# Expert routing in a four-stage transformer block: work on an expert moved nearer to its search, narrower counts, ranks by one running sum, another layout for the second bias

## The edit

- The counts are accumulated by 8 matmuls of 120 columns in place of 4 of 240, so the fold on VectorE reads 120 columns.
- Keys above the high limit are set to 65535 in `low_of`, so the low passes count against the constant 1024, and the separate count of higher keys goes.
- The rank of a token comes from one running sum over three matmuls that accumulate in one place (`ones`, `before`, and `minus_before` shifted by a tile), with the number of sure tokens added to the first column; the slot list uses the same form. Slot numbers are parted into high and low by rounding in f32.
- The pieces of an expert on TensorE stand one to two passes earlier in its turn, and the first half of its second product is done in the same turn; the windows on VectorE are packed earlier too.
- GpSimd splits the second bias in tiles of 128 x 8, in layer 0 only, and the parts go through DRAM into three partitions.
- In turn 7 each half of a scatter is issued ahead of a gather.

```diff
-    SPAN = TILES // 4
+    SPAN = TILES // 8
...
-                for row in (0, 32, 64):
-                    sp.dma_start(b2_raw[row:row + 1, :, :], d["L0_ffn_b2"].rearrange("(a e) n -> a e n", a=1)).then_inc(b2_loaded, 16)
+                if layer == 0:
+                    sp.dma_start(b2_raw[:], d["L0_ffn_b2"].rearrange("e (a j) -> (e a) j", j=E)).then_inc(b2_loaded, 16)
+                    sp.wait_ge(b2_step, SPLITS)
+                    for part in range(3):
+                        sp.dma_start(b2_parts[part, :].rearrange("(a j) -> a j", j=E), b2_split[:, part, :]).then_inc(b2_stored, 16)
+                    sp.wait_ge(b2_stored, 16 * 3)
+                sp.dma_start(b2_rows[:], b2_parts.rearrange("a (e n) -> a e n", n=D)).then_inc(b2_back, 16)
...
-                        link(dve.tensor_tensor_scan(upto[:], ones_f[:], p_list[:, TILES:2 * TILES], 0.0, ALU.mult, ALU.add))
-                        link(dve.tensor_tensor(order[:], upto[:], p_list[:, 0:TILES], ALU.add))
-                        link(dve.scalar_tensor_tensor(slot[:], order[:], 1.0, chosen[par][:], ALU.add, ALU.mult))
+                        link(dve.tensor_tensor_scan(order[:], ones_f[:, 0:TILES], p_list[:, 0:TILES], 0.0, ALU.mult, ALU.add))
+                        link(dve.scalar_tensor_tensor(slot[:], order[:], 0.5 - LOW / 2, chosen[par][:], ALU.add, ALU.mult))
 
                     def parts():
-                        link(dve.tensor_scalar(slot_i[:], slot[:], -1.0, None, ALU.add))
-                        dve.tensor_scalar(low[:], slot_i[:], LOW - 1, None, ALU.bitwise_and).then_inc(lv, 1)
-                        done[0] += 1
-                        link(dve.tensor_scalar(high[:], slot_i[:], 6, None, ALU.arith_shift_right))
-
-                    def narrow():
-                        dve.tensor_copy(low_b[:], low[:]).then_inc(lv, 1)
-                        done[0] += 1
-                        link(dve.tensor_copy(high_b[:], high[:]))
+                        link(dve.tensor_scalar(rounded[:], slot[:], ROUND_64, None, ALU.add))
+                        link(dve.tensor_scalar(high_b[:], rounded[:], -ROUND_64, None, ALU.add))
+                        link(dve.scalar_tensor_tensor(low_b[:], slot[:], LOW / 2 - 0.5, high_b[:], ALU.add, ALU.subtract))
...
+                            if l != lists[0]:
+                                add_back(e - 3, 1)
+                            slots, parts, tiles_are, tiles, lane_chunk, copy_parts, result = listing(l, l % 2)
+                            slots(), parts()
+                            if l == lists[0]:
+                                add_back(e - 3, 0)
+                            tiles_are(), tiles()
                             for c in range(CHUNKS // 2):
                                 lane_chunk(c)
-                            add_back(e - 3, l - lists[0])
                             copy_parts(), result()
                         return
                     windows = [[] for _ in range(PASSES)]
                     if lists:
-                        slots, parts, narrow, tiles_are, tiles, lane_chunk, copy_parts, result = listing(lists[0], 1 - par)
+                        slots, parts, tiles_are, tiles, lane_chunk, copy_parts, result = listing(lists[0], 1 - par)
                         chunks = [lambda c=c: lane_chunk(c) for c in range(CHUNKS // 2)]
-                        windows = [[slots], [parts, narrow], [tiles_are, chunks[0]], [tiles], [chunks[1]], chunks[2:4], [copy_parts], [result]]
+                        windows = [[slots, parts], [tiles_are, chunks[0]], [tiles], chunks[1:3], [chunks[3]], [copy_parts], [result], []]
                     if e >= 3:
-                        windows[4].append(lambda: add_back(e - 3, 0))
-                        windows[6].append(lambda: add_back(e - 3, 1))
+                        windows[2].append(lambda: add_back(e - 3, 0))
+                        windows[4].append(lambda: add_back(e - 3, 1))
...
-                            dve.wait_ge(tops_counted, e + 1)
-                            link(dve.tensor_reduce(ahead[:], p_rank[:, 3 * TILES:4 * TILES], AX.X, ALU.add))
-                            link(dve.tensor_scalar(wanted[:], ahead[:], -1.0, float(CAP), ALU.mult, ALU.add))
...
-                            dve.tensor_scalar(higher[:], high_of[:], high_limit[:, 0:1], None, ALU.is_gt).then_inc(topped, 1)
-                            link(dve.scalar_tensor_tensor(low_of[:], high_of[:], high_limit[:, 0:1], low_key, ALU.is_equal, ALU.mult))
+                            note(dve.tensor_scalar(higher[:], high_of[:], high_limit[:, 0:1], None, ALU.is_gt))
+                            link(dve.scalar_tensor_tensor(level_key[:], high_of[:], high_limit[:, 0:1], low_key, ALU.is_equal, ALU.mult))
+                            link(dve.scalar_tensor_tensor(low_of[:], higher[:], 65535.0, level_key[:], ALU.mult, ALU.add))
                     dve.scalar_tensor_tensor(equal[:], low_key, low_limit[:, 0:1], level[:], ALU.is_equal, ALU.mult).then_inc(marked, 1)
-                    link(dve.scalar_tensor_tensor(above[:], low_of[:], low_limit[:, 0:1], higher[:], ALU.is_gt, ALU.add))
+                    link(dve.scalar_tensor_tensor(above[:], low_of[:], low_limit[:, 0:1], higher[:], ALU.is_gt, ALU.max,
+                                                  accum_out=sure[:]))
...
-                    link(dve.tensor_reduce(sure[:], p_rank[:, 2 * TILES:3 * TILES], AX.X, ALU.add))
-                    link(dve.tensor_scalar(need[:], sure[:], -1.0, float(CAP), ALU.mult, ALU.add))
-                    link(dve.tensor_tensor_scan(total[:], ones_f[:], p_rank[:, TILES:2 * TILES], 0.0, ALU.mult, ALU.add))
-                    link(dve.tensor_tensor(rank[:], total[:], p_rank[:, 0:TILES], ALU.add))
-
-                    link(dve.scalar_tensor_tensor(within[:], rank[:], need[:, 0:1], equal[:], ALU.is_lt, ALU.mult))
+                    link(dve.tensor_tensor_scan(rank[:], ones_f[:, 0:TILES], p_rank[:, 0:TILES], 0.0, ALU.mult, ALU.add))
+
+                    link(dve.scalar_tensor_tensor(within[:], rank[:], float(CAP), equal[:], ALU.is_lt, ALU.mult))
...
-                        pe.matmul(p_list[:, 0:TILES], before[:], chosen[lpar][:], start=True, stop=True)
-                        pe.matmul(p_list[:, TILES:2 * TILES], ones[:], chosen[lpar][:], start=True, stop=True).then_inc(chosen_ranked, 1)
+                        pe.matmul(p_list[:, 0:TILES], ones[:], chosen[lpar][:], start=True, stop=False)
+                        pe.matmul(p_list[:, 0:TILES], before[:], chosen[lpar][:], start=False, stop=False)
+                        pe.matmul(p_list[:, 1:TILES], minus_before[:], chosen[lpar][:, 0:TILES - 1], start=False, stop=True).then_inc(chosen_ranked, 1)
...
+                    turned = [lambda h=h: turn_rows(h) for h in range(2)] if compute else []
+                    ups = [lambda m=m: up(m) for m in range(8)] if compute else []
+                    downs = [lambda t=t: down(t) for t in range(SLOTS)] if compute else []
+                    late = [lambda t=t: down(t, c - 1, 1 - par) for t in range(4, SLOTS)] if rest else []
                     if compute:
-                        pieces = [[], [], [], [lambda: turn_rows(0)], [lambda: turn_rows(1)], [lambda: up(0)], [lambda: up(1)],
-                                  [lambda: up(2), lambda: up(3)], [lambda: up(4), lambda: up(5)], [lambda: up(6), lambda: up(7)]]
-                    if rest:
-                        late = [lambda t=t: down(t, c - 1, 1 - par) for t in range(SLOTS)]
-                        for n, some in enumerate((late[0:2], late[2:4], late[4:6], late[6:7], late[7:8])):
-                            pieces[n] = some + pieces[n]
+                        pieces = [late[0:2], late[2:4], turned, ups[0:1], ups[1:2], ups[2:4], ups[4:6], ups[6:8], downs[0:2], downs[2:4]]
+                    if isinstance(e, int) and e >= E:
+                        pieces[0:3] = [late[0:1], turned[0:1] + late[1:2], turned[1:2] + late[2:4]]
                     if isinstance(e, int) and e == E + 1:
-                        pieces.append([lambda t=t: down(t) for t in range(SLOTS)])
+                        pieces.append(downs[4:8])
                     if not seek:
 
                         for n, piece in enumerate(sum(pieces, [])):
-                            if lists and n == 4:
+                            if lists and n == 6:
                                 for q in range(CHUNKS // 2):
                                     list_chunk(E - 2, q)
+                            if lists and n == 7:
                                 list_fold(E - 2)
-                            if lists and n == 5:
+                            if lists and n == 8:
                                 rank_chosen(E - 1, (E - 1) % 2)
-                            if lists and n == 11:
+                            if lists and n == 14:
                                 for q in range(CHUNKS // 2):
                                     list_chunk(E - 1, q)
```

(107 more changed lines are left out.)

## The computation

```python
def balanced_assignment(scores):
    T, E = scores.shape
    C = T // E
    taken = jnp.zeros((T,), dtype=bool)
    parts = []
    for e in range(E):
        s = jnp.where(taken, -jnp.inf, scores[:, e])
        _, idx = jax.lax.top_k(s, C)
        parts.append(idx)
        taken = taken.at[idx].set(True)
    return jnp.concatenate(parts)
...
norm = layer_norm(feat, ln_g, ln_b)
scores = norm @ centroids.T
sort_by_expert = balanced_assignment(scores)
routed = feat[sort_by_expert].reshape(E, C, D)
h = layer_norm(routed, ln_g, ln_b)
h = gelu(einsum('ecd,edf->ecf', h, w1) + b1[:, None, :])
h = einsum('ecf,efd->ecd', h, w2) + b2[:, None, :]
out = routed + h          # and back to the tokens' own places
```

## Where the time went without the edit

| | before |
|---|---|
| median of 3 executions | 1368.25 us (1368.07 to 1371.45) |
| profiled execution: time, span | 1372.03 us, 1370.2 us |
| busy PE (TensorE matmul) | 1120.5 us, 82% |
| busy DVE (VectorE) | 928.7 us, 68% |
| busy POOL (GpSimd) | 800.3 us, 58% |
| busy ACT (ScalarE) | 676.7 us, 49% |
| DMA, mean | 35 GB/s |

### One profiled run, no edit

The page is one execution under the profiler, slowest core; times in us unless marked ns, Lnnn a source line. Parts: engine busy times, 40 slices in busy tenths (PEclk is TensorE's granted clock), DMA queues, the critical chain, the costliest instruction groups (busy, mean ns, idle before and its releaser), DMA issues. The chain is left out here.

```text
span 1370.2 us, 33178 instructions
## 1 busy us (share of the span) xinstructions
PE 1120.5 (82%) x11134; PEld 710.8 (52%) x11134; DVE 928.7 (68%) x2835; ACT 676.7 (49%) x1452; POOL 800.3 (58%) x850
## 2 busy tenths in 40 slices
PE   4999999999999995347889983779996635998995
PEld 1444444444444443114666753769995312666773
DVE  7677767777777766788888403855555789888800
ACT  3777677767777663103333452675553400443343
POOL 2788887888788873404556574735552212456656
PEclk9999999999999998656999996979998755999997
DMA  7000000000000003201112225000000500122221
GB/s 187 2 1 0 0 0 0 0 0 0 0 0 0 0 2 95 76 1 31 54 53 75 57 69 144 2 1 1 0 0 0 171 0 18 45 60 60 63 70 45
DMA packets 55273, 47.28 MB, mean 35 GB/s; under 512 B 12566, under 2 KB 46614, under 8 KB 55196
## 3 DMA queue, kind: packets, MB, share of 16 engines
q1 hardware_dynamic: 44172, 27.92, 7.3%
q0 software_dynamic: 8192, 17.84, 4.6%
q10 hardware_dynamic: 2832, 0.54, 0.2%
HBM read 28.45 MB, written 17.83 MB: 34 GB/s over the span
## 5 line engine op out<-in xcount | busy, mean ns | idle before, releaser
L347 POOL TENSOR_TENSOR patt_aa<-patt_aa,causal_aa 128x512 f32<-128x512 f32 x256 | 319.3, 1275 | 73.3 <-DVE patt_aa L526 71.5
L526 DVE TENSOR_TENSOR patt_aa<-p_second_aa,first_aa 128x512 f32<-128x512 f32 x384 | 247.4, 686 | 134.2 <-ACT first_aa L422 130.6
L422 ACT ACTIVATE first_aa<-p_first_aa 128x512 f32<-128x512 f32 x384 | 208.4, 596 | 136.3 <-PE p_first_aa L625 132.4
L625 PE MATMUL p_second_aa<-q_t_aa,k_t_aa 32*128 32x512 f32 x768 | 235.0, 642 | 0.0
L625 PE MATMUL p_first_aa<-q_t_aa,k_t_aa 32*128 32x512 f32 x768 | 217.4, 642 | 15.2 <-ACT first_aa L422 14.9
L1432 POOL DMA_INDIRECT rows_e<-norm_rows,index_e x128 | 127.4, 995 | 172.5 <-DVE index_e L1125 116.5
L1380 ACT ACTIVATE rows_t_e<-p_t_e,bias,gain 128x512 f32<-128x512 f32 x32 | 24.9, 778 | 269.2 <-PE p_t_e L1252 269.2
L1342 PE MATMUL p_cnt_e<-reach_e,ones_e 128*128 128x240 bf16 x448 | 86.7, 322 | 84.6 <-DVE reach_e L1185 84.6
L644 PEld LDWEIGHTS p_z_aa<-patt_aa,v_aa 128*32 128x32 f32 x3072 | 72.2, 109 | 147.4 <-issue 78.8
L1261 PE MATMUL p_h_e<-rows_t_e,w_e 128*128 128x512 f32 x256 | 140.4, 664 | 0.2
L1390 ACT ACTIVATE hid_e<-p_h_e,b_e 128x512 f32<-128x512 f32 x128 | 88.0, 688 | 86.4 <-PE p_h_e L1261 86.2
(11 more groups left out here) (269 smaller groups left out, 2188.8 us busy)
## 6 DMA issues: line engine op xcount, KB each, us to landing
norm_rows<-norm_n SPq DMA_DIRECT2D x32, 288.0 KB, 2.7
w_e<-L_ffn_w SPq DMA_DIRECT2D x32, 256.0 KB
x<-L_attn_a_x SPq DMA_DIRECT2D x8, 512.0 KB, 7.3
x<-ffn_rows SPq DMA_DIRECT2D x7, 512.0 KB, 7.3
rows_e<-norm_rows,index_e POOLq DMA_INDIRECT x128
ffn_rows<-yb_e,index_e POOLq DMA_INDIRECT x64
out<-yb_e,index_e POOLq DMA_INDIRECT x64
x<-ffn_rows SPq DMA_DIRECT2D x2, 256.0 KB, 3.7
```

Of the source, the lines that this page charges most:

```text
L347: pool.tensor_tensor(patt[n % LAG][:, b, :, :], patt[n % LAG][:, b, :, :], causal[:, None, :].broadcast_to([P, 4, P]), ALU.mult).then_inc( ...
L422: act.activation(first[n % 2][:, b, :], p_first[b][:], ACT.Identity).then_inc(first_copied, 1)
L526: dve.tensor_tensor(patt[n % LAG][:, b, :, :].rearrange("p h q -> p (h q)"), p_second[(2 * n + b) % ROOMS][:], first[n % 2][:, b, :], ALU. ...
L625: pe.matmul(out[:], k_t[par][rows, half, keys * P:(keys + 1) * P], q_t[par][rows, half, :, queries * P:(queries + 1) * P], start=True, sto ...
```

## Measured

New time over old: 0.9679, so faster.

| | before | after |
|---|---|---|
| median of 4 executions | 1369.85 us | 1328.46 us |
| profiled execution, span | 1370.2 us | 1326.4 us |
| ratio, with 95% interval | | 0.9679 (0.966 to 0.9698) |

One of the four executions of the changed kernel took 2575.13 us; it is in its median and left out of the ratio, and nothing kept shows why it was slow. Beside the kernel before on another chip the changed kernel took 1327.24 us, ratio 0.9668 (0.9646 to 0.9691).

The account below looks back on a forecast made before the run. In the expert stages VectorE bounds the front of each turn, TensorE its end, and GpSimd the time after the last search. Sum: 1368 - 16 (bias) - 8 (turns 0, 1) + 4 (turns 2 to 6) - 16 (tail) = 1332 us, range 1317 to 1347.

Parts of the forecast that it names:

- The bias split: Start of both expert stages: narrow split stops slowing two compare pairs and one `cand` on VectorE, about 8 us a stage, -16.
- The tail: After the last search: scatters fill GpSimd's 9.53 us idle, four second products already done; about 8 us a stage, -16.
- Turns 0 and 1 without the bias: Searches nearly without TensorE work: narrower fold and fewer rank and list operations gain 2 us a turn, -8 over both layers.
- Turns 2 to 6: VectorE's windows move into passes it bounds, TensorE bounds two more: no gain, 0.4 us loss a turn, +4.
- The strongest way to the other side: Crowded TensorE delays every pass of turns 2 to 6 by 0.6 us, 48 us, ending about 1380; slower given 0.03.

## Review

### Why the prediction was right, and where it was not

The forecast was 1332 us (1317 to 1347), faster; measured were 1328.46 us. Its sum had four terms: two were met, one came out at three quarters of its size, one had the wrong sign. The time fell because VectorE is no longer held at the start of each stage (-17.6 us for both), because work after the last search no longer waits for GpSimd's order (-15.5), and because the search and its lists are shorter (-19.3, of which the new order of work takes 9.8 back).

**The bias split, forecast -16: the largest cause that is one edit.** GpSimd split the second bias on one partition at a time, at 1 to 2.2 us an operation, while VectorE ran the first search. VectorE's operations on SBUF waited out each of them: 3.53 us for a pair of compares that takes 0.73. The forecast counted two pairs and one step `cand`; the small steps `high_of` and `passed` were held too, about 1.5 us a stage. With only this split put back into the changed kernel turn 0 grew by 8.8 us in each layer and the kernel took 1342.06 us in place of 1327.24; with only the narrow split added to the old kernel turn 0 fell by the same 8.8 us and the kernel took 1353.34 in place of 1373.27. That is 17.6 us in the turns, and 14.8 and 19.9 us in the two times.

**The tail, forecast -16: measured -15.5.** After the last search the old kernel's GpSimd has three gathers of eight issues each, the first just begun, and 32 scatters to go, one issue about every 1.27 us. The forecast said that scatters ahead of gathers fill its 9.53 us of idle time, that the half expert of products done earlier shortens TensorE's part, and that the two engines then stand about level. The tail fell from 79.9 to 72.1 us, and TensorE now sets its end: GpSimd waits 3.49 us for the last add. The gain needs both edits: with only GpSimd's old order put back it is 79.0, with only the old order of the other engines' work 75.5 and 76.2, and in the old kernel, which has both and its longer list operations too, 79.9 (no run has both with all else changed). So the new work order alone brings about 1 us and the new GpSimd order alone about 4; together they bring 7.8. With GpSimd's old order the scatters come late, by the chain of waits ScalarE waits for one of them before it refills a buffer, and TensorE waits 4.36 us for ScalarE, so work done earlier on TensorE is lost there. One detail was off: the forecast put four second products, about 4 us, as already done, but counted from the end of the last search TensorE has 9 matmuls of the second product and its bias and 4 to 5 of the first less to do, about 3.2 us by its busy time in the turn that took them up.

**Turns 0 and 1 without the bias, forecast -8: measured about -6.** The narrower fold gave 1.0 us in turn 0 and up to 1.3 in turn 1 (408 to 283 ns, 8 passes), as sized: with only the counts put back to 240 columns the two turns grew by that, and the kernel took 1333.94 us in place of 1327.24. The fewer rank and list operations gave the rest, about 0.5 us a turn, where a whole 1.0 had been put down for them.

**Turns 2 to 6, forecast +4: this step was wrong.** It said that VectorE's savings bring nothing there and that the forward-moved windows and two more passes bound by TensorE cost 0.4 us a turn net. Measured were -1.5 us in layer 0 and -2.2 in layer 1, -3.7 in all, 7.7 us off the term; some 1.4 of it come from one turn of the kernel before at a granted clock of 0.94. Half of the step held: the new order does cost time there. The other half failed, that a shorter search would not show in turns where TensorE is busy. With the old order kept and all else changed, turns 2 to 6 were 6.8 us a stage shorter than before, 1.35 a turn (2.1 in turn 2, about 1.0 to 1.3 in the others): the shorter search shows in them almost in full (it is about 1.5 in turns 0 and 1). The new order takes 1.0 a turn of that back. In turn 2 it is 2.0, for the most part work moved up from the tail (TensorE busy 20.65 us there against 17.45). In turns 3 to 6 it is 0.7: by the gaps between the counts, the early windows on VectorE are fuller and TensorE sets the pace of the late passes; which of the two moves costs more was not tested apart. The forecast had the two at a net +0.4 a turn; they came to -0.4. The new order by itself thus gains next to nothing: it costs 4.5 to 5.3 us a stage in the turns and returns 3.4 to 4.1 in the tail. That it could be left out at no loss is likely (1322.51 against 1327.24 us, ratios 0.9645 and 0.9668 to the kernel before) and, with overlapping intervals, not settled.

The strongest way to the other side, a crowded TensorE that delays every pass of turns 2 to 6 by 0.6 us, did not come: TensorE sets the pace in half the passes of a turn, but the turn is 0.3 us shorter than before and TensorE's busy time in it is 24.6 us (24.5 before).

The split by cause, both stages, from the turn lengths: bias -17.6, tail -15.5, the shorter search with its lists -5.8 in turns 0 and 1 and -13.5 in turns 2 to 6, the new order +9.8 there, all else -1.2; together the 43.8 us of span. The search, which is several edits, is thus the largest sum, -19.3, and the forecast had -8 for it.

### What to carry to other kernels

Look at what GpSimd does while VectorE is on the critical path: eight small operations on one partition cost 8.8 us a stage, though GpSimd's own work was needed much later; put such work on all partitions, or at another time. When two engines finish a stage level, a reordering on one pays in full only together with one on the other (1 and 4 us alone, 7.8 together), so test them apart and together. And where two engines take turns, look at the gap of each pass and not at the busy sums: here moving work between passes with the busy sums unchanged moved the turn by 0.7 us.

### What the runs showed of the hardware that was not expected

While GpSimd's operations held VectorE's compares (3.51 us for a pair), its `passed` (1.02 us for 0.17) and `cand` (2.18 us for 0.25), the fold between them, which reads PSUM, kept its 0.28 us, though a GpSimd cast ran from 566.38 to 567.48 us beside it. And halving the matmuls' width at twice their number left TensorE's busy time for the counts where it was, 7.8 us in turn 0, at a granted clock of 0.50 in both kernels, the 1.2 GHz level.
